# Putting one matrix product and one GELU ahead of their neighbours in the steady loop of a four-layer residual chain

## The edit

In the looped steps (2 to 7) TensorE issues the h1 product of block i ahead of the temporal product of block i-1, and ScalarE runs `hidden(i)`, the GELU of h1 and its high part, ahead of `gates(i-1)`, the four tanhs of the gate and their high parts. Step 1 keeps its order. VectorE and GpSimd keep theirs.

```diff
@@ TensorE
             def step(i):
+                h1_product(i)
                 temp_product(i - 1)
-                h1_product(i)
                 soma_product(i, lambda m: mod_product(i) if m == 2 else None)
                 z_product(i)
@@ ScalarE
             def step(i, first=False):
+                if not first:
+                    hidden(i)
                 gates(i - 1)
-                hidden(i)
+                if first:
+                    hidden(i)
                 soma_gelu(i, 0)
                 context_hi(i, 0)
```

## The computation

```python
ctx = causal_ema(x, tau_ctx)                        # recurrence over the tokens
wg = sigmoid([x, ctx] @ Wg.T + bg);  gated = x * wg
h1 = gelu(x @ Wn1.T + bn1)                          # 128 channels
mod = 0.5 + sigmoid(h1 @ Wn2.T + bn2)               # one weight per trace and token
traces = [causal_ema(gated * mod[..., d], tau[d]) for d in (0, 1)]
temporal = sum_d traces[d] * softmax(blend)[d]
gate = sigmoid(temporal @ Wtemp.T + btemp)
soma = gelu(x @ Wsoma.T + bsoma)
out = (soma * gate) @ Wout.T
x = x + layernorm(out) * gamma + beta
# three more layers, computed in stage 2, which the change does not touch
```

## Where the time went without the edit

| | |
|---|---|
| time, median of 3 runs | 830.3 us (827.28 to 830.43) |
| span of the profiled execution | 830.4 us |
| TensorE matmul busy | 779.3 us (94%) |
| VectorE busy | 581.2 us (70%) |
| ScalarE busy | 332.8 us (40%) |
| GpSimd busy | 204.4 us (25%) |
| granted TensorE clock, each slice | 9 tenths or more |

### Its profile

How to read it: one execution, slowest core, us unless ns; L and a number is a source line. 1 busy time by engine, 2 the same in 40 slices (tenths; PEclk the granted TensorE clock), 3 DMA queues, 4 the chain that set the end, 5 groups by cost and what they waited for, 6 DMA issues and landing times. The chain is left out here.

```text
span 830.4 us, 11627 instructions
## 1 busy us (share of the span) xinstructions
PE 779.3 (94%) x3628; PEld 629.9 (76%) x3628; DVE 581.2 (70%) x883; ACT 332.8 (40%) x553; POOL 204.4 (25%) x401
## 2 busy tenths in 40 slices
PE   6989998999899999999999989997999999999997
PEld 5877886787687777777778768775788888888886
DVE  3696695796877878679679579866565656645655
ACT  5535332432423423434334333344635526335331
POOL 2003107107205404313511611835310111100100
PEclk9999999999999999999999999999999999999999
DMA  7211201302302201201221231343321121112102
GB/s 242 76 49 53 76 26 52 102 5 72 101 0 76 76 25 63 85 29 38 64 75 25 51 126 51 102 157 122 115 90 55 57 68 62 64 64 75 38 26 77
DMA packets 38494, 58.39 MB, mean 70 GB/s; under 512 B 10544, under 2 KB 11568, under 8 KB 38464
## 3 DMA queue, kind: packets, MB, share of 16 engines
q1 hardware_dynamic: 38080, 57.48, 21.4%
q0 software_dynamic: 384, 0.53, 0.2%
HBM read 41.19 MB, written 16.81 MB: 70 GB/s over the span
## 5 line engine op out<-in xcount | busy, mean ns | idle before, releaser
L609 PE MATMUL pc<-x_h,wg_h 128*128 128x512 f32 x256 | 102.6, 401 | 0.0
L611 PE MATMUL pc<-x_h,wg_l 128*128 128x512 f32 x256 | 100.7, 393 | 0.0
L610 PE MATMUL pc<-x_l,wg_h 128*128 128x512 f32 x256 | 100.6, 393 | 0.0
L509 POOL TENSOR_TENSOR stage_a<-stage_a,beta_row 128x512 f32<-128x512 f32 x32 | 51.3, 1621 | 116.4 <-DMA stage_a<-in_x_dram 116.3
L1345 DVE TENSOR_TENSOR_SCAN stage_b<-alpha,carry,stage_b 128x512 f32<-128x512 f32 x64 | 79.5, 1284 | 0.0
L1307 DVE SCALAR_TENSOR_TENSOR gate<-gate,soma 128x512 f32<-128x512 f32 x32 | 30.8, 976 | 56.2 <-ACT gate L1001 56.2
L703 PE MATMUL pm<-t_h,wt_h 128*128 128x512 f32 x128 | 52.4, 409 | 14.1 <-DVE stage_a L1400 11.6
L1034 ACT ACTIVATE stage_b<-pc,col_bg 128x512 f32<-128x512 f32 x32 | 22.1, 689 | 107.9 <-PE pc L611 106.8
L1001 ACT ACTIVATE gate<-pm,col_btemp 128x512 f32<-128x512 f32 x32 | 21.6, 689 | 96.3 <-PE pm L705 70.7
L609 PE MATMUL pc<-c_h,wg_h 128*128 128x512 f32 x128 | 50.6, 396 | 6.6 <-DVE c_l L1277 6.6
L611 PEld LDWEIGHTS pc<-x_h,wg_l 128*128 128x128 f32 x256 | 48.4, 189 | 11.0
(11 more groups left out here) (212 smaller groups left out, 1944.2 us busy)
## 6 DMA issues: line engine op xcount, KB each, us to landing
stage_a<-in_x_dram SPq DMA_DIRECT2D x32, 256.0 KB, 3.1
x_scratch<-stage_a SPq DMA_DIRECT2D x32, 256.0 KB, 2.0
x_tok<-x_scratch SPq DMA_DIRECT2D x32, 256.0 KB, 2.7
x_tok<-in_x_dram SPq DMA_DIRECT2D x30, 256.0 KB, 2.7
out_dram<-ctx_t SPq DMA_DIRECT2D x28, 256.0 KB, 2.0
mod<-mod_scratch SPq DMA_DIRECT2D x8, 512.0 KB, 3.6
stage_b<-in_L_cond_weight_dram SPq DMA_DIRECT2D x2, 1024.0 KB, 5.5
stage_a<-in_L_cond_Wsoma_dram SPq DMA_DIRECT2D x1, 1024.0 KB, 9.3
```

Of the source, the lines that this page charges most:

```text
L509: nc.gpsimd.tensor_tensor(x_again[:, k % 2, :], x_again[:, k % 2, :], beta_row[:, :], ALU.add).then_inc(beta_in, 1)
L609: nc.tensor.matmul(acc, ah, bh, start=start and q == 0, stop=False)
L610: nc.tensor.matmul(acc, ah, bl, start=False, stop=False)
L611: last = nc.tensor.matmul(acc, al, bh, start=False, stop=stop and q == n - 1)
```

## On the chip

Change in run time: +9.5%.

The kernel takes 907.84 us after the change (906.12 to 909.92, 4 runs) against 830.13 us before. The ratio is 1.0946, with a 95% interval of 1.0923 to 1.0970: slower, by 77.7 us.

The account below looks back on a forecast made before the run. TensorE bounds a step up to the temporal product, then VectorE's chain ends last. Per step 13.1 - 2.4 = 10.7 us, 64 in six: 830.3 + 64 = 894, plus 2 for the clock: 896 us, 8 in 10 between 880 and 914.

Parts of the forecast that it names:

- an operand that is not ready: TensorE, h1 product first: x_l comes late behind GpSimd's four reciprocal roots, so TensorE idles some 12 us each looped step.
- The temporal product ends 13.1 us later: TensorE, each looped step: the temporal product ends at about 220.4 instead of 207.3, and the gates move with it.
- 2.4 us a step come back on VectorE: VectorE, first three gate operations: with GpSimd done by then they take some 2.4 us less per step.
- ScalarE's new order counts nothing: ScalarE: the GELU leaving its queue shortens a wait of soma, but z still follows c_l, so nothing is counted.
- the clock, put at 2 us in all: TensorE after standing still for 12 us: a lower clock might be granted for a while; 2 us added to 894.
- The strongest way to the other side: GpSimd's chain shrinks, x_l is ready soon after the transposes, h1 fills a wait of about 1.5 us: about 821 us.

## Review

### Why the prediction was right, and which term was too small

The prediction was 896 us, with 880 to 914 as its range; 907.84 us was measured. Direction and main mechanism held, and one term was sized wrongly: what the clock costs behind TensorE's new wait. The range was wide enough to hold that error.

- **Main cause: an operand that is not ready.** The prediction said that `x_l`, the low part of the transposed block that the h1 product needs, comes some 12 us after the last transpose, behind four reciprocal roots in GpSimd's order, and that nothing of that chain would move. Measured: six waits of TensorE for `x_l`, 72.4 us together. With GpSimd's four subtractions put ahead of the roots, the changed kernel falls from 907.8 to 853.1 us. In the old order these 12 us were hidden behind the temporal product, which was held up for only 1.4 us in the step read.
- **The temporal product ends 13.1 us later.** This was the prediction's first term for each step. Measured: 14.9 us later in a step, of which 2.0 are the clock; the other 12.9 are the wait and the h1 product that now stands in front, less the short wait that fell away.
- **2.4 us a step come back on VectorE.** The prediction expected that VectorE's gate operations would no longer run beside GpSimd's work. Measured: 2.21 us between the end of the temporal product and the first product of the gate z with the context. The pair of gate products takes 1.30 us instead of 2.69 and the first low part 0.69 instead of 1.78; GpSimd is idle by then, where before it was in the middle of its last subtraction and of the additions of beta. Two of these additions took 3.45 us before and take 2.50 after. With the subtractions ahead of the roots, and with ScalarE's order changed alone, the gates also come when GpSimd is idle, and the same operations take 1.29 to 1.31 and 0.69 us. That sharing is the reason is read from these overlaps and was not isolated by a run. The Trainium skill, "SBUF — State Buffer", section "SBUF: two separate sides", describes a port pair that VectorE's operations with two SBUF inputs and GpSimd's operations that read SBUF hold by turns; the trace agrees, with 1.78 us against 0.69 for the same operation.
- **ScalarE's new order counts nothing.** With TensorE's order changed alone the kernel took 908.4 us against 907.8 with both: right. The reason given, that z waits for `c_l`, the low part of the context, either way, is borne out: TensorE's waits for soma and for the low part of h1 add up to 12.1 us without ScalarE's change and to 12.1 with it. On TensorE's old order ScalarE's change does cost something: alone it took 854.8 us, 25 more than before.
- **The step that was mis-sized: the clock, put at 2 us in all.** The prediction named a lower clock after the wait as possible and added 2 us for the whole kernel, where about 2 us fall in each step. After each 12 us wait the first eight to ten h1 matmuls ran at a granted clock of 0.50, 0.63 us each instead of 0.39, and this cost 1.96 us in the step read and 12.5 us in the six. With matmuls of no use filling the wait the clock stayed at 1.00 and the time fell by 11.5 us, to 896.3. By the prediction's own sum, 894 us without the clock's term, this gives about 906 us. The Trainium skill, "TensorE: Matmul & The Clock Gate", section "HAM oscillation — how this bites in real kernels", tells of a loop in which the wait ahead of every tile makes each one start cold; this trace agrees, at six starts of about 2 us each.
- **The strongest way to the other side**, that GpSimd's chain would shrink and h1 fill an existing wait of 1.5 us for about 821 us, did not come: from the first to the last subtraction of `x_l` it took 13.3 us in the step read after and 13.4 before. Even with the chain shortened, by the four subtractions ahead of the roots, the kernel took 853.1 us and not 821: the wait was still 3.2 us on average, h1 itself put the temporal product back by 2.7 us, and the clock fell behind most of the waits.

### What to carry to other kernels

Before an operation is moved ahead of another, read for each of the two when its last operand is made; here that of the one was 12 us later than that of the other, and the old order hid it. What makes an operand late can be an engine with little to do (GpSimd, 25% busy) whose program order puts it behind other work: the remedy to try is there, and it took back 55 of 78 us. The other 23 us stayed, so the old order was the better one even then. A new wait of TensorE can cost more than its length: here the work behind each wait of 12 us started at half clock and lost about 2 us more. Price that per wait and multiply by the number of steps.

### What the runs showed of the hardware

In the run with `x_l` ahead of the roots, five of TensorE's waits were 2.96 or 2.97 us long. Behind four of them matmuls took 0.63 us instead of 0.39, at a mean granted clock of 0.53 to 0.57, and from h1 to the end of the temporal product 1.5 to 3.0 us were lost; behind the fifth the clock stayed at 1.00. Behind the six waits of 12 us in the changed kernel 1.9 to 2.3 us were lost each time, so a wait four times as long lost no more here. With 252 matmuls in these waits whose results nobody reads, the clock stayed at 1.00 and the kernel became 11.5 us faster.
